# An eight-core transformer layer: one 64 KB store issued by ScalarE instead of SyncE, and two groups of products exchanged on TensorE

## The chip, the cores and the metric

The kernel runs on the 8 cores of one Trainium2 chip. Each core works on 2 of the 16 sequences, without any exchange between cores. The metric is device time in microseconds of the slowest core, as the median of several executions.

## What is computed

The reference is one pre-layernorm layer: retention-like attention with a decay per head, then a mixture of experts. The change touches only the last step, the sum over the experts:

```
x = x + attention(layernorm(x))                     # x: (16, 512, 128)
xf = layernorm(x)
logits = xf @ router_w;  probs = softmax(logits)    # 8 experts
topw, topi = top_k(probs, 2);  combine = scatter of topw at topi
h  = silu(einsum('nd,edf->nef', xf, w1))
ye = einsum('nef,efd->ned', h, w2)
routed = einsum('ne,ned->nd', combine, ye)
shared = sigmoid(xf @ shared_gate_w) * (silu(gate) * up @ shared_down)
x = x + routed + shared
```

All 8 experts are computed for every token; the weights `combine` are zero for six of them. The shared expert counts as a ninth (number 8).

## The kernel before

Every engine has its instructions written out by hand, in one fixed order, and engines wait for each other through semaphores. A sequence has 512 tokens, in 4 tiles of 128; tile (s, t) is tile t of sequence s. In the last phase the work per tile is: TensorE multiplies each expert's hidden values by its `w2` (`down`), 9 products of 128x128x128 in float32, each of them two instructions on TensorE. The products of a tile are made in groups, each group in a PSUM bank of its own and with one semaphore step when it is done. `GROUPS` lists the experts of the three groups: (0,1,2,3), (4,5), (6,7,8). The first two are weighed and added up by VectorE (`combine`, line 984: even experts onto `res`, odd ones onto `accs`), in steps of one instruction per expert. The third is weighed by ScalarE (`weigh`, line 647) into three slots of `accs`. GpSimd then adds four slots of `accs` to two (line 482), to one (484), and to `res` (486), in `total`, and gives the step `pool_out`. SyncE waits for it and issues the store of the tile.

The last tile, (1,3), goes another way. Its experts 6 to 8 are multiplied early and weighed by ScalarE (line 655), GpSimd adds them up in `total_last` (lines 493 and 495), and its experts 0 to 5 come one by one at the very end of TensorE's program. VectorE adds them and closes the tile itself (line 988, `dve_out`).

So at the end of the program tile (1,2) is finished by GpSimd and tile (1,3) by VectorE, and SyncE stores both, in this order, 64 KB each, with `store_tile` (line 417). The three stores ahead of them (`store`, line 413) take 128 KB each. SyncE's program ends with a wait for all stores (line 434). ScalarE issues one DMA only, a load of 64 KB at the start (line 544).

Which bank a group uses is set by `PSUM_PLAN`, a list of uses of each bank in order; before a group is written, `claim` waits for what frees the use before it in that bank (`freed`).

Of the kernel before, what the change touches and what calls it, by code (L numbers as in the profile page):

```python
# [9 lines left out]
SEQ = BATCH // NCORES  # L10
H, HD = 16, 8
E = 8
P = 128
NT = T // P
# [8 lines left out]
GROUPS = [(0, 1, 2, 3), (4, 5), (6, 7, 8)]  # L23
LAST_GROUPS = [(6, 7, 8), (0,), (1,), (2,), (3,), (4,), (5,)]
# [17 lines left out]
    (0, 0, 2), (1, 1, 1),  # L42
)
WARM_UP = 15
LAST = (SEQ - 1, NT - 1)


WARM_BANK = 7
# [8 lines left out]
     ("up", 0, 2), ("out", 1, 0), ("down", 0, 0, 0), ("down", 0, 1, 2), ("up", 1, 3), ("up", 1, 6), ("down", 0, 3, 2),  # L57
     ("down", 1, 2, 0), ("down", 1, 3, 6)],
# [3 lines left out]
     ("down", 1, 0, 2), ("down", 1, 3, 1)],  # L62
    [("kv", 0, 1), ("u", 0, 1), ("x", 1, 1), ("s", 1, 0, 1), ("s", 1, 1, 0), ("y", 1, 0, 0), ("gm", 1), ("up", 0, 6),
# [1 line left out]
    [("s", 0, 0, 0), ("y", 0, 0, 0), ("kv", 1, 1), ("s", 1, 1, 3), ("up", 0, 1), ("out", 1, 1), ("down", 0, 0, 2),  # L65
     ("up", 1, 2), ("up", 1, 5), ("down", 0, 3, 1), ("down", 1, 1, 1), ("down", 1, 3, 4)],
    [("s", 0, 0, 1), ("qk", 1, 0), ("y", 0, 1, 0), ("y", 1, 1, 1), ("up", 0, 8), ("up", 1, 0), ("down", 0, 2, 1),
     ("down", 1, 0, 0), ("down", 1, 2, 1)],
]


def weighted_on_pool(s, p, g):
    return (s, p, g) in POOL_SCORES


def pool_scores(s, p, g):

    return sum(at <= (s, p, g) for at in POOL_SCORES)


def dve_scores(s, p, g):

    groups = [(r, u, f) for r in range(SEQ) for u in range(HALVES) for f in range(NQ) if not weighted_on_pool(r, u, f)]
    return sum(at <= (s, p, g) for at in groups)


def groups(s, t):

    return LAST_GROUPS if (s, t) == LAST else GROUPS


def down_count(s, t, g):

    return (s * NT + t) * len(GROUPS) + (g if (s, t) == LAST else g + 1)

# [7 lines left out]
def preln_layer_kernel(nc, x_d, wqkv_d, wo_d, w1_d, w2_d, rw_d, gn_d, decay_d, ident_d, mats_d, sel_d, out_d):  # L103
# [3 lines left out]
    ACT = mybir.ActivationFunctionType  # L107
# [3 lines left out]
    out_v = out_d.rearrange("b (h p n) c -> b p h n c", p=P, n=2)  # L111

    ctx = ExitStack()
    with ctx:
        def sb(name, shape, dt=f32):
            return ctx.enter_context(nc.sbuf_tensor(name, shape, dt))

        def sem(name):
            return ctx.enter_context(nc.semaphore(name))
# [56 lines left out]
        res = sb("res", [P, SEQ, NT, C])  # L176
# [23 lines left out]
        accs = sb("accs", [P, 3, 4, C])  # L200
# [5 lines left out]
        def place(*use):  # L206

            return next((b, uses.index(use)) for b, uses in enumerate(PSUM_PLAN) if use in uses)

        def bank(*use):  # L210
            return banks[place(*use)[0]]

        def tile(v, t):
            return v[:, t * P:t * P + P]
# [52 lines left out]
        out_stored = sem("out_stored")  # L267
# [12 lines left out]
        pe_down = sem("pe_down")  # L280
# [18 lines left out]
        act_moe = sem("act_moe")  # L299
        act_last = sem("act_last")  # L300
# [30 lines left out]
        dve_moe = sem("dve_moe")  # L331
# [34 lines left out]
        def moe_base(s, t):  # L366

            return (s * NT + t) * 6

        def tile_summed(s, t):  # L370

            return (dve_out, 1) if (s, t) == LAST else (pool_out, s * NT + t + 1)

        def freed(what, s, *at):

            if what == "x":
                return [(dve_xlo, 2 * s + at[0] + 1)]
            if what == "qk":
                return [(dve_q, 2 * s + at[0] + 1), (dve_k, 2 * s + at[0] + 1)]
            if what == "kv":  # L380
                return [(dve_kt, 2 * s + at[0] + 1)]
            if what == "s":
                return [(act_s, pool_scores(s, *at)) if weighted_on_pool(s, *at) else (dve_s, dve_scores(s, *at))]
            if what == "u":
                return [(dve_state, 2 * s + at[0] + 1)]
            if what == "y":
                return [(act_yn, 2 * s + 2) if at[0] else (dve_y, 2 * s + 1)]
            if what == "gm":
                return [(gn_mean, s + 1)]
            if what == "out":  # L390
                return [(dve_x1, 2 * s + at[0] + 1)]
            if what == "x2":
                return [(act_x2, 2 * s + at[0] + 1)]
            if what == "lg":
                return [(act_lg, s + 1)]
            if what == "up":
                n = at[0]
                return [(dve_up, s + 1) if n == UP else (act_silu, s * SILUS + max(n, 1))]
            t, g = at
            if (s, t) == LAST:  # L400
                return [(dve_moe, moe_base(s, t) + g) if g else (act_last, 3)]
            return [(dve_moe, moe_base(s, t) + (4, 6)[g]) if g < 2 else (act_moe, (s * NT + t) * 3 + 3)]

        block = ctx.enter_context(nc.Block())

        @block.sync
        def _(sp):
            def load(dst, src, loaded):
                sp.dma_start(dst, src).then_inc(loaded, 16)

            def store(s, h):
                sp.wait_ge(*tile_summed(s, 2 * h + 1))
                sp.dma_start(out_v[s][:, h], res[:, s, 2 * h:2 * h + 2]).then_inc(out_stored, 16)

            def store_tile(s, t):
                sp.wait_ge(*tile_summed(s, t))
                sp.dma_start(out_v[s][:, t // 2, t % 2], res[:, s, t]).then_inc(out_stored, 16)

            load(xin[:, 0, 0:2], x_v[0][:, 0], x_loaded[0])
            load(xin[:, 0, 2:4], x_v[0][:, 1], x_loaded[1])  # L420
            load(wqkv[:], wqkv_d, wqkv_loaded)
            load(mats[:], mats_d, mats_loaded)
            load(xin[:, 1].rearrange("p (h n) c -> p h n c", n=2), x_v[1], x_loaded[2])
            load(state_decay[:], decay_d.rearrange("p (n c) -> p n c", c=CHUNK), tables_loaded)
            sp.wait_ge(x_loaded[2], 16)
            load(w1, w1_d, w1_loaded)
            for dst, src in ((avg8, sel_d), (gnp, gn_d), (wo, wo_d), (rw, rw_d), (w2, w2_d)):
                load(dst[:], src, ffn_loaded)
            store(0, 0)
            store(0, 1)  # L430
            store(1, 0)
            store_tile(1, 2)
            store_tile(1, 3)
            sp.wait_ge(out_stored, 16 * 5)

        @block.gpsimd
        def _(pool):
# [50 lines left out]
            def total_last():  # L488

                s, t = LAST  # L490
                acc = accs[:, 2]
# [39 lines left out]
        def _(act):  # L531
            def copy(out, in_):
                return nc.scalar.activation(out, in_, ACT.Copy)  # L533
# [5 lines left out]
            def wqkv_high():  # L539
                act.wait_ge(wqkv_loaded, 16)  # L540
                copy(wqkv_hi[:], wqkv[:]).then_inc(act_whi, 1)

            def load_ident():
                nc.scalar.dma_start(ident[:], ident_d).then_inc(ident_loaded, 16)

# [93 lines left out]
                nc.scalar.activation(out, bank("up", s, n)[:, :], ACT.Silu).then_inc(act_silu, 1)  # L639

            def weigh(s, t):
                act.wait_ge(pe_down, down_count(s, t, 2))
                act.wait_ge(dve_route, (s + 1) * ROUTE)
                if s * NT + t >= 2:
                    act.wait_ge(pool_out, s * NT + t - 1)
                for n, e in enumerate(GROUPS[2]):
                    nc.scalar.activation(accs[:, t % 2, n, :], tile(bank("down", s, t, 2), n), ACT.Copy,  # L647
                                         scale=cw[:, s, t, e:e + 1]).then_inc(act_moe, 1)

            def weigh_last():  # L650
                s, t = LAST
                act.wait_ge(pe_last, 1)
# [84 lines left out]
            weigh_last()  # L737
            weigh(1, 1)
            weigh(1, 2)

        @block.vector
        def _(dve):
# [223 lines left out]
            def combine(s, t, g):  # L966

                dve.wait_ge(pe_down, down_count(s, t, g))
                dve.wait_ge(dve_route, (s + 1) * ROUTE)
                last = (s, t) == LAST  # L970
                beside = accs[:, 2, 2, :] if last else accs[:, t % 2, 3, :]
                for n, e in enumerate(groups(s, t)[g]):
                    y, w = tile(bank("down", s, t, g), n), cw[:, s, t, e:e + 1]
                    acc = beside if e % 2 else res[:, s, t, :]
                    if last and e < 2:
                        dve.wait_ge(*((act_last, 3) if e else (pool_last, 2)))
                    if e >= 2:
                        dve.wait_ge(dve_moe, moe_base(s, t) + e - 1)
                    if e == 1 and not last:
                        if s * NT + t >= 2:  # L980
                            dve.wait_ge(pool_out, s * NT + t - 1)
                        nc.vector.tensor_scalar(acc, y, w, None, ALU.mult).then_inc(dve_moe, 1)
                    else:
                        nc.vector.scalar_tensor_tensor(acc, y, w, acc, ALU.mult, ALU.add).then_inc(dve_moe, 1)  # L984
# [134 lines left out]
            combine(1, 1, 0)  # L1119
            combine(1, 1, 1)  # L1120
            combine(1, 2, 0)
            combine(1, 2, 1)
            combine(1, 3, 1)
            combine(1, 3, 2)
            combine(1, 3, 3)
# [380 lines left out]
```

## Time and profile before

| | |
|---|---|
| median of 3 runs | 76.06 us (75.95 to 76.16) |
| the profiled execution | 75.23 us |
| span of its slowest core | 73.3 us (cores: 72.8 to 73.3 us) |
| TensorE busy | 65.9 us, 90% of the span, 827 matmul instructions |
| VectorE, ScalarE, GpSimd busy | 75%, 56%, 47% |
| granted clock of TensorE in the page's 40 slices | 9 tenths or more in every one |

The time of an execution is longer than the span, which runs from the first to the last instruction of a core. Times in the rows below are from the start of the span of the slowest core, core 1. In a timeline row the first number is the start, the second the busy time, then the engine, the line and the operation, the tiles written and read, and how many instructions the row merges; the square bracket has the engine's idle time before it, and what ended it. SPq and ACTq are the sequencers of SyncE and ScalarE, where they issue DMAs.

### The profile page before, as it was taken

The page shows a single profiled execution, that of the slowest core. Times are in us where ns is not written, and L with a number is a line of the kernel's source. Part 1 is how long each engine was busy: PE and PEld are TensorE (multiplying, and loading weights), DVE is VectorE, ACT ScalarE, POOL GpSimd, SP SyncE. Part 2 cuts the span into 40 slices and gives each one's busy share as a digit, 9 for nine tenths or more (in the row PEclk, how much of TensorE's full clock was granted, in tenths as well). Part 3 has the DMA queues.
Part 4 walks back from the last instruction along what each step waited for, and adds up shares of the span by engine and source line. Part 5 has one row for each costly group of instructions (what it writes and reads, how often), then busy time and mean ns, then how long its engine had stood idle before and what let it go on. Part 6 is the DMA issues. An engine that isn't in the chain of part 4 may idle for free.

```text
span 73.2 us, 2221 instructions; the slowest of 8 cores (72.8 to 73.3 us)
## 1 busy us (share of the span) xinstructions
PE 65.9 (90%) x827; PEld 54.0 (74%) x827; DVE 55.2 (75%) x237; ACT 40.6 (56%) x111; POOL 34.6 (47%) x50
## 2 busy tenths in 40 slices
PE   3997999989999589999799999999999999999800
PEld 2444996766786576786498889989988889999700
DVE  1393899999959969799869289894999960894940
ACT  6204299919664489220746998346657389454400
POOL 6433055994996097643003005200485008879850
PEclk9999999999999999999999999999999999999999
DMA  0968477700000000000000000000000200020022
GB/s 7 205 132 254 106 285 170 274 0 4 9 0 9 0 0 0 13 0 0 0 9 0 0 0 0 0 0 4 9 0 0 72 0 0 0 72 0 0 76 72
DMA packets 2730, 3.26 MB, mean 45 GB/s; under 512 B 544, under 2 KB 2464, under 8 KB 2720
## 3 DMA queue, kind: packets, MB, share of 16 engines
q1 hardware_dynamic: 2576, 3.06, 15.4%
q8 instruction: 6, 0.10, 0.6%
q10 hardware_dynamic: 144, 0.07, 0.3%
q14 instruction: 4, 0.03, 0.2%
HBM read 2.60 MB, written 0.52 MB: 43 GB/s over the span
## 4 chain that ended last, share of the span: by engine, by line
PE 70%; DVE 11%; DMA 6%; ACT 3%; issue 2%; POOL 2%; SPq 1%; POOLq 1%; ACTq 0%
PE bank L1334 20%; PE bank L1142 7%; DMA wqkv<-in_wqkv 6%; PE bank L1143 6%; PE bank L1144 6%; PE bank L1243 5%; PE bank L1270 5%; PE bank L1286 3%; PE bank L1200 3%; PE bank L1216 3%; PE bank L1300 2%; PE bank L1172 2%; PE bank L1311 2%; PE bank L1163 2%; DVE kt L813 1%
## 5 line engine op out<-in xcount | busy, mean ns | idle before, releaser
L1334 PEld LDWEIGHTS bank<-w,hh 128*128 128x128 f32 x144 | 17.4, 192 | 0.6
L1334 PE MATMUL bank<-w,hh 128*128 128x128 f32 x144 | 17.8, 275 | 0.0
L639 ACT ACTIVATE hh<-bank 128x512 f32<-128x512 f32 x16 | 9.2, 602 | 3.8 <-PE bank L1144 3.6
L984 DVE SCALAR_TENSOR_TENSOR res<-bank,cw,res 128x128 f32<-128x128 f32 x24 | 8.1, 339 | 3.6 <-PE bank L1334 3.6
L482 POOL TENSOR_TENSOR accs<-accs 128x256 f32<-128x256 f32 x7 | 5.1, 729 | 11.0 <-DVE accs L984 6.2
L465 POOL TENSOR_TENSOR sm<-sm,mats 128x512 f32<-128x512 f32 x7 | 8.8, 1281 | 1.5 <-ACT sm L533 1.5
L647 ACT ACTIVATE accs<-bank,cw 128x128 f32<-128x128 f32 x21 | 6.2, 369 | 2.7 <-PE bank L1334 2.6
L569 ACT ACTIVATE qbd<-qt,mats 128x256 f32<-128x256 f32 x13 | 6.0, 507 | 1.9 <-DVE qt L791 1.9
L1142 PE MATMUL bank<-x2T_hi,w_hi 128*128 128x512 f32 x16 | 6.9, 434 | 0.0
L1342 PE MATMUL bank<-idle_in 128*128 128x384 bf16 x19 | 5.8, 481 | 1.1 <-DVE idle_in L991 1.1
L1143 PE MATMUL bank<-x2T_lo,w_hi 128*128 128x512 f32 x16 | 6.3, 396 | 0.0
L1144 PE MATMUL bank<-x2T_hi,w_lo 128*128 128x512 f32 x16 | 6.3, 393 | 0.0
L475 POOL TENSOR_TENSOR rs<-ve,mhalf 128x2 f32<-128x2 f32 x4 | 2.8, 698 | 7.1 <-DVE ve L906 7.1
L819 DVE TENSOR_TENSOR sm<-bank,mats 128x512 f32<-128x512 f32 x9 | 6.0, 682 | 0.0
L984 DVE SCALAR_TENSOR_TENSOR accs<-bank,cw,accs 128x128 f32<-128x128 f32 x17 | 5.8, 341 | 0.0
L1342 PEld LDWEIGHTS bank<-idle_in 128*128 128x128 bf16 x19 | 2.5, 135 | 3.4 <-issue 2.2
L1216 PE MATMUL bank<-vbd,kt 128*64 128x64 f32 (+1 forms) x64 | 3.9, 238 | 1.0 <-DVE kt L813 1.0
L1216 PEld LDWEIGHTS bank<-vbd,kt 128*64 128x64 f32 (+1 forms) x64 | 2.8, 134 | 2.6 <-ACT vbd L533 1.1
L1270 PE MATMUL bank<-sm,vbd 64*32 64x128 f32 x256 | 4.6, 273 | 0.1
L470 POOL TENSOR_TENSOR grs<-gve,mhalf 128x1 f32<-128x1 f32 x2 | 1.1, 567 | 7.5 <-DVE gve L882 7.5
L1200 PE MATMUL bank<-qbd,kT 32*64 32x256 f32 x128 | 4.5, 387 | 0.0
L1270 PEld LDWEIGHTS bank<-sm,vbd 64*32 64x32 f32 x256 | 3.6, 105 | 0.7 <-issue 0.5
(119 smaller groups left out, 147.3 us busy)
## 6 DMA issues: line engine op xcount, KB each, us to landing
hh<-in_w SPq DMA_DIRECT2D x1, 640.0 KB, 4.1
w<-in_w SPq DMA_DIRECT2D x1, 576.0 KB, 4.8
out<-res SPq DMA_DIRECT2D x3, 128.0 KB, 1.9
xin<-in_x SPq DMA_DIRECT2D x2, 128.0 KB, 2.5
xin<-in_x SPq DMA_DIRECT2D x1, 256.0 KB, 5.3
state_decay<-in_decay SPq DMA_DIRECT2D x1, 224.0 KB, 5.4
mats<-in_mats SPq DMA_DIRECT2D x1, 200.0 KB, 5.1
wqkv<-in_wqkv SPq DMA_DIRECT2D x1, 192.0 KB, 4.5
```

What stands on the lines that cost most here:

```text
L465: nc.gpsimd.tensor_tensor(weighed(s, p, g), weighed(s, p, g), rep(causal, 2 * HQ), ALU.mult).then_inc(pool_s, 1)
L639: nc.scalar.activation(out, bank("up", s, n)[:, :], ACT.Silu).then_inc(act_silu, 1)
L647: nc.scalar.activation(accs[:, t % 2, n, :], tile(bank("down", s, t, 2), n), ACT.Copy, scale=cw[:, s, t, e:e + 1]).then_inc(act_moe, 1)
L984: nc.vector.scalar_tensor_tensor(acc, y, w, acc, ALU.mult, ALU.add).then_inc(dve_moe, 1)
L1142: nc.tensor.matmul(out, w_hi, x_hi, start=True, stop=False)
L1143: nc.tensor.matmul(out, w_hi, x_lo, start=False, stop=False)
L1144: return nc.tensor.matmul(out, w_lo, x_hi, start=False, stop=True)
L1200: last = nc.tensor.matmul(by_head(out), kT[rows, s, own], qbd[rows, s, :, own], start=True, stop=True)
L1216: ins = nc.tensor.matmul(out.rearrange("p (q j d) -> p q j d", q=2, j=PAIRS), kt[keys, s, n, rows], diag_of(s, n, r, half), start=start, s ...
L1270: last = nc.tensor.matmul(by_head(bank("y", s, p, c)[rows, (t % 2) * PAIRED:(t % 2) * PAIRED + PAIRED]), vbd[keys, s, t, j, rows], weighed ...
L1334: mm = nc.tensor.matmul(tile(bank("down", s, t, g), n), tile(hh[:, s, e, :], t), tile(w2, e), start=True, stop=True)
L1342: nc.tensor.matmul(banks[WARM_BANK][:, 0:3 * P], idle_in[:, 0:P], idle_in[:], start=True, stop=True)
```

## The change

Tile (1,2) gets an order of groups of its own, `LATE_GROUPS`: ScalarE's group (6,7,8) is now its second, VectorE's (4,5) its third. Its store is taken from SyncE's program and put behind ScalarE's last weigh. The other edits follow from that: the two groups keep the banks that they had (the numbers in `PSUM_PLAN` are exchanged), `freed` looks at which experts a group has, and `weigh` looks up its group's number.

```
-LAST = (SEQ - 1, NT - 1)
+LAST, LATE = (SEQ - 1, NT - 1), (SEQ - 1, NT - 2)
+LATE_GROUPS = [(0, 1, 2, 3), (6, 7, 8), (4, 5)]
...
-    return LAST_GROUPS if (s, t) == LAST else GROUPS
+    return LAST_GROUPS if (s, t) == LAST else LATE_GROUPS if (s, t) == LATE else GROUPS
...
-            if (s, t) == LAST:
-                return [(dve_moe, moe_base(s, t) + g) if g else (act_last, 3)]
-            return [(dve_moe, moe_base(s, t) + (4, 6)[g]) if g < 2 else (act_moe, (s * NT + t) * 3 + 3)]
+            own = groups(s, t)[g]
+            if E in own:
+                return [(act_last, 3) if (s, t) == LAST else (act_moe, (s * NT + t) * 3 + 3)]
+            return [(dve_moe, moe_base(s, t) + own[-1] + 1)]
...
-            store_tile(1, 2)
             store_tile(1, 3)
             sp.wait_ge(out_stored, 16 * 5)
...
+            def store_late():
+                s, t = LATE
+                act.wait_ge(*tile_summed(s, t))
+                nc.scalar.dma_start(out_v[s][:, t // 2, t % 2], res[:, s, t]).then_inc(out_stored, 16)
...
             def weigh(s, t):
-                act.wait_ge(pe_down, down_count(s, t, 2))
+                g = groups(s, t).index(GROUPS[2])
+                act.wait_ge(pe_down, down_count(s, t, g))
...
             weigh(1, 1)
             weigh(1, 2)
+            store_late()
...
             combine(1, 2, 0)
-            combine(1, 2, 1)
+            combine(1, 2, 2)
             combine(1, 3, 1)
```

On TensorE, at the end of the program, the groups of tile (1,2) stand like this before. Bank 2 has its experts 0 to 3, bank 7 its experts 4 and 5, bank 3 its experts 6 to 8; the rows behind are the first two single experts of tile (1,3). A name in brackets is a semaphore that the row waits for.

```order
L1334 MATMUL bank2<-w2,hh 128x128 [waits act_moe]
L1334 MATMUL bank2<-w2,hh 128x128 x3
L1334 MATMUL bank7<-w2,hh 128x128 [waits dve_moe]
L1334 MATMUL bank7<-w2,hh 128x128
L1334 MATMUL bank3<-w2,hh 128x128 [waits dve_moe]
L1334 MATMUL bank3<-w2,hh 128x128 x2
L1334 MATMUL bank4<-w2,hh 128x128 [waits act_moe]
L1334 MATMUL bank5<-w2,hh 128x128 [waits dve_moe]
```

And with the change, where line 1334 has become 1342:

```order
L1342 MATMUL bank2<-w2,hh 128x128 [waits act_moe]
L1342 MATMUL bank2<-w2,hh 128x128 x3
L1342 MATMUL bank3<-w2,hh 128x128 [waits dve_moe]
L1342 MATMUL bank3<-w2,hh 128x128 x2
L1342 MATMUL bank7<-w2,hh 128x128 [waits dve_moe]
L1342 MATMUL bank7<-w2,hh 128x128
L1342 MATMUL bank4<-w2,hh 128x128 [waits act_moe]
L1342 MATMUL bank5<-w2,hh 128x128 [waits dve_moe]
```

The three products for bank 3 now stand ahead of the two for bank 7. Nothing else has moved on TensorE.

On ScalarE the end of the program before is the weighing of tiles (1,3) (bank 0), (1,1) (bank 1) and (1,2) (bank 3):

```order
L655 ACTIVATE accs<-bank0,cw 128x128 [waits dve_route,pe_last]
L655 ACTIVATE accs<-bank0,cw 128x128 x2
L647 ACTIVATE accs<-bank1,cw 128x128 [waits pool_out,dve_route,pe_down]
L647 ACTIVATE accs<-bank1,cw 128x128 x2
L647 ACTIVATE accs<-bank3,cw 128x128 [waits pool_out,dve_route,pe_down]
L647 ACTIVATE accs<-bank3,cw 128x128 x2
```

With the change one row stands behind them:

```order
L662 ACTIVATE accs<-bank0,cw 128x128 [waits dve_route,pe_last]
L662 ACTIVATE accs<-bank0,cw 128x128 x2
L654 ACTIVATE accs<-bank1,cw 128x128 [waits pool_out,dve_route,pe_down]
L654 ACTIVATE accs<-bank1,cw 128x128 x2
L654 ACTIVATE accs<-bank3,cw 128x128 [waits pool_out,dve_route,pe_down]
L654 ACTIVATE accs<-bank3,cw 128x128 x2
L547 DMA out<-res 128x128 [waits pool_out]
```

The store is the last thing in ScalarE's program, behind its last weigh, and on SyncE only the store that waits for `dve_out` is left behind the three large ones.

## Rows read from the trace of the kernel before

**Rows 1.** The cores: span, and mean granted TensorE clock.

```profile
core 1: 73.3 us, clock 1.000
```

**Rows 2.** The chain that ended last, core 1, in order of time: start, us, what.

```profile
60.56 7.38 PE bank L1334 x66
...
70.22 0.49 POOLq L114
```

**Rows 3.** Timeline of the last microseconds, core 1: VectorE, ScalarE, GpSimd, SyncE.

```profile
66.85 0.35 DVE L984 SCALAR_TENSOR_TENSOR res<-bank,cw,res 128x128 f32<-128x128 f32 x1 [0.95 <-PE bank L1334]
...
67.89 0.34 DVE L984 SCALAR_TENSOR_TENSOR res<-bank,cw,res 128x128 f32<-128x128 f32 x1
67.96 0.88 ACT L647 ACTIVATE accs<-bank,cw 128x128 f32<-128x128 f32 x3 [1.13 <-PE bank L1334]
68.15 0.34 DVE L984 SCALAR_TENSOR_TENSOR accs<-bank,cw,accs 128x128 f32<-128x128 f32 x1
68.28 0.46 POOL L486 TENSOR_TENSOR res<-res,accs 128x128 f32<-128x128 f32 x1
...
68.92 0.72 POOL L482 TENSOR_TENSOR accs<-accs 128x256 f32<-128x256 f32 x1 [0.19 <-ACT accs L647]
...
69.70 0.34 DVE L984 SCALAR_TENSOR_TENSOR accs<-bank,cw,accs 128x128 f32<-128x128 f32 x1
69.73 0.46 POOL L484 TENSOR_TENSOR accs<-accs 128x128 f32<-128x128 f32 x1
70.08 0.29 DVE L988 TENSOR_TENSOR res<-res,accs 128x128 f32<-128x128 f32 x1
70.26 0.45 POOL L486 TENSOR_TENSOR res<-res,accs 128x128 f32<-128x128 f32 x1
70.74 0.81 SPq L417 DMA_DIRECT2D out<-res  x2
```

**Rows 4.** The two stores of line 417, 64 KB each: issue time, time to landing.

```profile
L417 SPq DMA_DIRECT2D out<-res x2: 333/382/430, 70.7 to 71.1; - x2
...
DMA to landing us min/median/max: 1.7/1.7/1.8
```

**Rows 5.** SyncE's waits over the whole span: total, times, longest.

```profile
SPq L114 <- DMA out<-res: 1.3, 1, 1.3
```

**Rows 6.** Timeline of GpSimd: two adds that don't depend on each other.

```profile
65.57 0.46 POOL L486 TENSOR_TENSOR res<-res,accs 128x128 f32<-128x128 f32 x1
65.99 0.45 POOL L493 TENSOR_TENSOR accs<-accs 128x128 f32<-128x128 f32 x1
```

**Rows 7.** Timeline, 51.9 to 56.1: small VectorE adds, and GpSimd adds beside.

```profile
51.97 0.18 DVE L941 TENSOR_TENSOR m<-mats,ix 128x32 f32<-128x32 f32 x1
...
52.20 0.74 POOL L482 TENSOR_TENSOR accs<-accs 128x256 f32<-128x256 f32 x1 [6.01 <-DVE accs L984]
...
53.02 0.50 POOL L484 TENSOR_TENSOR accs<-accs 128x128 f32<-128x128 f32 x1
...
53.11 0.45 DVE L943 TENSOR_TENSOR m<-mats,ix 128x32 f32<-128x32 f32 x1
...
55.58 0.46 POOL L486 TENSOR_TENSOR res<-res,accs 128x128 f32<-128x128 f32 x1
...
55.63 0.46 DVE L945 TENSOR_TENSOR m<-m 128x32 f32<-128x32 f32 x1
```

**Rows 8.** Stretches of the end: length, engines' busy time, clock, DMA share, GB/s.

```profile
71.20:72.00 0.80, 0.00 (x0) 0.00 (x0) 0.00 (x0) 0.00 (x0) 0.00 (x0) 1.00 0.28 83
72.00:72.50 0.50, 0.00 (x0) 0.00 (x0) 0.00 (x0) 0.00 (x0) 0.00 (x0) 1.00 0.45 130
```

**Rows 9.** The three stores of line 413, 128 KB each, core 1.

```profile
DMA to landing us min/median/max: 2.0/2.0/2.2
```

**Rows 10.** ScalarE's only DMA, the load of line 544: issue time, landing.

```profile
L544 ACTq DMA_DIRECT2D ident<-in_ident x1: 379/379/379, 0.9 to 0.9; - x1
...
DMA to landing us min/median/max: 2.7/2.7/2.7
```

More of the change, by code:

```diff
@@ L67 @@
     [("s", 0, 0, 1), ("qk", 1, 0), ("y", 0, 1, 0), ("y", 1, 1, 1), ("up", 0, 8), ("up", 1, 0), ("down", 0, 2, 1),
-     ("down", 1, 0, 0), ("down", 1, 2, 1)],
+     ("down", 1, 0, 0), ("down", 1, 2, 2)],
 ]
@@ L646, in weigh @@
                 for n, e in enumerate(GROUPS[2]):
-                    nc.scalar.activation(accs[:, t % 2, n, :], tile(bank("down", s, t, 2), n), ACT.Copy,
+                    nc.scalar.activation(accs[:, t % 2, n, :], tile(bank("down", s, t, g), n), ACT.Copy,
                                          scale=cw[:, s, t, e:e + 1]).then_inc(act_moe, 1)
```

2 rows, old and new, of the table PSUM_PLAN are left out of this document.

## The prediction

> **What bounds the kernel now.** I read the cores first: core 1 is the longest, at full granted clock [rows 1], and the eight spans lie within 0.5 us. A gain has to come on every core, and the same instructions run on each. The chain that ended last says where the end comes from: TensorE without a gap from 60.56 (66 passes in 7.38 us), then ScalarE's weighing and GpSimd's adds, the last in a row that ends at 70.71 [rows 2]. One 128x128 product is two passes, so it costs 2 x 7.38 / 66 = 0.224 us.
>
> The timeline of the last 7 us shows why [rows 3]. Names: A is tile (1,2), the last but one; B is tile (1,3), the last. VectorE takes A's experts 0 to 3 from 66.85, experts 4 and 5 at 67.89 and 68.15, then all six of B in steps of (69.70 - 68.15) / 6 = 0.26, and B's closing add at 70.08, done at 70.37. ScalarE gets A's experts 6 to 8 only at 67.96, after 1.13 us of waiting for TensorE; that is 5 products behind VectorE's 66.85 (66.85 + 5 x 0.224 = 67.97). GpSimd has been free for 0.19 us when ScalarE's third result lets it start A's sum at 68.92; its last add ends at 70.26 + 0.45 = 70.71. SyncE then issues A's store at 70.74, and B's behind it: the pair takes 0.81 and the second issue 0.43, so B's starts at 70.74 + 0.81 - 0.43 = 71.12 [rows 3, 4]. B was ready at 70.37 and has stood 0.75 us behind A's store. It lands 1.75 us after its issue (between 1.7 and 1.8) [rows 4], at 72.87; SyncE's last wait of 1.3 us from 71.55 gives the same [rows 5]. The remaining 0.4 us up to 73.27 are the program's end. So the end is: ready time of A, plus the issue of A's store (0.38), plus one landing.
>
> **Part 1: A's experts 6 to 8 ahead of 4 and 5 on TensorE.** Nothing is added; three products pass two.
> - ScalarE starts 2 x 0.224 = 0.45 earlier, at 67.51, and is done at 68.39. It has been idle since before, so nothing delays it.
> - Experts 4 and 5 come 3 products later: ready at 67.97 where VectorE took them at 67.89. VectorE's row of adds has no gap from there on, so the 0.08 runs through to B's last add: 70.16 for 70.08. Expert 5 of A then ends at 68.15 + 0.08 + 0.34 = 68.57.
> - GpSimd needs three things for A's sum: ScalarE (68.39, plus the 0.08 that lay between 68.84 and 68.92), VectorE (68.57, plus the same 0.08: 68.65) and itself. Its previous add starts at 68.28 and an independent one can follow 0.42 later (65.57 to 65.99) [rows 6], at 68.70. GpSimd itself is now last, with VectorE only 0.05 behind. So the sum starts 68.92 - 68.70 = 0.22 earlier, not 0.45, and ends at 70.49.
>
> **A price inside part 1.** B's closing add has both inputs in SBUF and would start at 70.16, inside GpSimd's last add (70.04 to 70.49). Before, it began 0.11 before the end of GpSimd's middle add and took 0.29, undisturbed. Two earlier places show the pair: a small VectorE add with two SBUF inputs takes 0.18 while GpSimd is idle (its next add, at 52.20, ends 6 us of waiting), but 0.45 and 0.46 when it starts 0.09 and 0.05 after a GpSimd add; both end 0.04 to 0.05 after that add's end (53.56 against 53.52, 56.09 against 56.04) [rows 7]. The same happens here. The held add ends 0.04 after 70.49, plus 0.29 - 0.18 = 0.11 because it is the longer one: 70.64, where 70.45 would be undisturbed. The bounds are nothing (70.45), and GpSimd's full end before it starts (70.49 + 0.04 + 0.29 = 70.82). I take 70.64, as the rows are of the same kind of instruction beside the same GpSimd adds.
>
> The Trainium skill, "SBUF — State Buffer", "Who interferes with whom", states it harder: a VectorE instruction with two SBUF inputs and a GpSimd one that reads SBUF exclude each other, and the second to issue blocks fully until the first finishes. By that sentence B's closing add would end at 70.82 and not 70.64. The trace agrees that it is held, but ends so close behind GpSimd's (0.04, when the add alone takes 0.18) that part of it must lie inside.
>
> **Part 2: A's store on ScalarE's queue.** SyncE loses one issue and one wait on GpSimd; ScalarE gains the same behind its last weigh, with nothing queued behind it but its program's end. SyncE now waits only for VectorE.
> - ScalarE issues A's store 0.03 after GpSimd's end (as 70.71 to 70.74 was for SyncE): 70.52. It lands about 72.22 at SyncE's 1.7.
> - SyncE issues B's store 0.03 after 70.64: 70.67, where it was 71.12. It lands 1.75 later, at 72.42.
> - Both stores now use the 16 DMA engines at once. Their packets keep the engines busy for 0.28 x 0.8 + 0.45 x 0.5 = 0.45 us together [rows 8], 0.22 each. The second is issued 0.15 after the first, so it can be kept waiting by 0.22 - 0.15 = 0.07. Bounds: none, and landing like one store of 128 KB, 2.0 to 2.2 from its issue [rows 9]. I take 0.05, near the packet arithmetic: 72.47.
> - How long a store from ScalarE's queue takes to land, no row shows. Its only transfer is a 64 KB load at the very start, 0.38 to issue and 2.7 to landing, amid the other loads [rows 10]. The low bound is SyncE's 1.7 [rows 4], the high one 2.7. I take 1.7: same size, same quiet end.
>
> The Trainium skill, "DMA: Bandwidth & Descriptors", "Issuing engines are not separate DMA queues", says that transfers started by different engines run on the same 16 DMA engines and interleave, and that a second issuing engine saves only the sequencer's time to start one. By that sentence the second queue saves at most the 0.38 between the two issues, less what interleaving costs: the sum would be 0.38, or with all of the 0.22 of packets paid, 0.16.
>
> **Sum.** Last landing 72.87 before, 72.47 after: 0.40. Span 73.27 to 72.87; the profiled execution's 75.23 to 74.83. The median of the runs shown is 76.06, 0.83 above the profiled one; what lies around the span is untouched, so I carry the difference over: 75.66.
>
> **Rivals.**
> 1. *ScalarE's queue lands late.* A's store takes the 2.7 of its one row: 70.52 + 2.7 = 73.22, 0.35 behind the present 72.87, so 76.41, slower. It decides from a landing of 72.87 - 70.52 = 2.35 on. For it: 70 us without a transfer on this queue. Against it: that row is a load in the crowded start. Chance 0.07.
> 2. *Neither hold nor sharing.* B's add ends at 70.45, SyncE issues at 70.48 and ScalarE's 70.52 is last: 72.27, gain 0.60, 75.46. Against it: rows 7 repeat. Chance 0.15.
> 3. *B's add waits out GpSimd's.* It ends at 70.82, is issued at 70.85 and lands at 72.60: gain 0.27, 75.79. Against it: both held adds of rows 7 end too soon after GpSimd's. Chance 0.10. (It is the rule of the Trainium skill, "SBUF — State Buffer", "Who interferes with whom", taken at its word.)
> 4. *The two stores land as one of 128 KB.* 70.52 plus 2.0 to 2.2 is 72.52 to 72.72: gain 0.15 to 0.35, 75.71 to 75.91. For it: the same bytes on the same engines. Against it: each store's own packets fill only 0.22. Chance 0.12. (The Trainium skill, "DMA: Bandwidth & Descriptors", "Issuing engines are not separate DMA queues", lets the two interleave.)
> 5. *The new order on TensorE does nothing for GpSimd*, because VectorE's 0.05 margin is gone. Then GpSimd ends up to 0.22 later, B's add is not held and B's store leaves at 70.48, A's at 70.74: 72.49, gain 0.38, 75.68. The time is that of the forecast; only the trace differs. Chance 0.08.
>
> My own sum has 0.48. The queue alone would bring nearly all of the 0.40; the 0.22 that TensorE's order gives GpSimd is mostly returned by the held add.
>
> **How the numbers follow.** A measurement of this kernel can tell about 0.3% (0.23 us) from no change. Forecast, rivals 2 and 5 are faster by more than that (0.71), rival 3 just so (0.06 of its 0.10), rival 4 in half its span (0.06): 0.83, of which I take 0.04 off to the middle since a forecast of 0.40 is less than twice the bound. Faster 0.79, same 0.15, slower 0.06. The range goes from rival 2 less 0.06 for the runs' scatter, 75.40, past the end of rival 4, 75.91, to 76.05; rival 1 stays outside.
>
> **What would show it.** In the profile after: ScalarE's last weigh after some 0.7 us of idleness instead of 1.13; GpSimd's last sum starting 0.42 after the add before it, with no idle time; B's closing add taking about 0.48 instead of 0.29; ScalarE's issue ahead of SyncE's, 0.15 apart; both landing 1.7 to 1.8 after issue. A store on ScalarE's queue that takes over 2.1 us, or a GpSimd that still ends at 70.7, would make the forecast's working wrong.

## The result, and the profile after

The changed kernel is faster: ratio 0.9956 to the kernel before, with a 95% interval of 0.9936 to 0.9976. On the 75.91 us that the kernel before took over 10 runs this is 0.33 us less; forecast was 0.40. (The median over all runs of the changed kernel is 75.72 us; it holds three disturbed executions, which the ratio leaves out.)

The cores of the profiled execution lie further apart than those of before.

```profile
core 1: 72.6 us, clock 0.994
core 2: 73.7 us, clock 1.000
core 4: 73.6 us, clock 0.995
```

To compare, I take from each core the **stretch**: from the start of VectorE's first weighed add of tile (1,2), which waits for TensorE, to the end of the span. The spans to two digits are the ends of a window over all of a trace, here core 1 before and core 2 after (length, then the engines' busy time).

```profile
0.00:73.27 73.27, 65.67 (x827) 53.71 (x827) 55.18 (x237) 40.61 (x111) 34.60 (x50) 1.00 0.16 44
```

```profile
0.00:73.66 73.66, 66.28 (x827) 54.09 (x827) 55.47 (x237) 40.60 (x111) 34.59 (x50) 1.00 0.17 44
```

Before, the stretch is 73.27 - 66.85 = 6.42 on core 1 [rows 3], but 6.30 to 6.33 on six cores (6.45 on core 0), and 6.31 in the median of the eight. Core 1 is thus not typical of its end. After, the timeline of the slowest core, core 2, answers to [rows 3] as follows (start, busy time, engine and line).

```profile
67.79 0.35 DVE L992 SCALAR_TENSOR_TENSOR res<-bank,cw,res 128x128 f32<-128x128 f32 x1 [0.95 <-PE bank L1342]
...
68.45 0.88 ACT L654 ACTIVATE accs<-bank,cw 128x128 f32<-128x128 f32 x3 [0.68 <-PE bank L1342]
...
69.22 0.46 POOL L487 TENSOR_TENSOR res<-res,accs 128x128 f32<-128x128 f32 x1
...
69.66 0.73 POOL L483 TENSOR_TENSOR accs<-accs 128x256 f32<-128x256 f32 x1
...
70.46 0.46 POOL L485 TENSOR_TENSOR accs<-accs 128x128 f32<-128x128 f32 x1
...
71.00 0.45 POOL L487 TENSOR_TENSOR res<-res,accs 128x128 f32<-128x128 f32 x1
71.10 0.50 DVE L996 TENSOR_TENSOR res<-res,accs 128x128 f32<-128x128 f32 x1
71.48 0.35 ACTq L547 DMA_DIRECT2D out<-res  x1
71.62 0.33 SPq L419 DMA_DIRECT2D out<-res  x1
```

Counted from 67.79 (and from 66.85 before), the reader can see:

| step | before | forecast | after |
|---|---|---|---|
| ScalarE starts weighing (1,2) | 1.11 | 0.66 | 0.66 |
| GpSimd starts its sum | 2.07 | 1.85 | 1.87 |
| GpSimd's last add ends | 3.86 | 3.64 | 3.66 |
| closing add starts, takes | 3.23, 0.29 | 3.31, 0.48 | 3.31, 0.50 |
| closing add ends | 3.52 | 3.79 | 3.81 |
| issues of the stores | 3.89, 4.27 | 3.67, 3.82 | 3.69, 3.83 |

GpSimd's sum follows its add before with no idle time in the brackets. The closing add starts inside GpSimd's last add and ends 0.15 behind its end, as forecast. The chain that ended last, in order of time, no longer runs through GpSimd at its end [rows 2]. It now runs through VectorE and the held add:

```profile
70.72 0.35 DVE accs L992
71.07 0.02 issue
71.10 0.50 DVE res L996
```

The stretch after is 5.88 to 5.91 us on five cores, but 6.26, 6.09 and 6.05 on three (cores 4, 6 and 7); the median is 5.90, 0.41 less than before. The DMAs of two cores' ends, by issue line with the time to landing, first core 5 (5.89), then core 4 (6.26), show at which step those are late.

```profile
out<-res ACTq DMA_DIRECT2D x1, 64.0 KB, 1.6
out<-res SPq DMA_DIRECT2D x1, 64.0 KB, 1.7
```

```profile
q14 instruction: 1, 0.01, 2.6%
...
out<-res ACTq DMA_DIRECT2D x1, 64.0 KB, 1.6
out<-res SPq DMA_DIRECT2D x1, 64.0 KB, 2.0
```

The steps up to the issues are alike on both; the second store lands late. On core 4 one instruction fetch (q14) fell into this window of 3.6 us, and took 0.026 x 16 x 3.6 = 1.5 us of one DMA engine. The other cores have such a fetch too, of 0.5 to 0.8 us (core 6: 0.007 x 16 x 4.6 = 0.5), and cores 6 and 7 are late with one no longer than those of the cores on time.

What the DMA engines moved shows more. These rows give GB/s in slices of 0.05 us from SyncE's issue on, first for core 5 (on time), then for core 6 (late).

```profile
GB/s 20 20 20 20 0 0 0 0 0 0 0 0 0 41 133 256 276 308 267 307 307 256 226 103 92 51 0 0 0 0 0 0 0 0 0 0 0 0 0 0
```

```profile
GB/s 0 0 0 0 0 0 0 0 0 0 0 0 0 0 123 205 297 307 287 277 277 287 267 195 93 10 0 0 0 0 0 0 0 0 0 0 0 0 0 0
```

On both, the last packets fall in the slice that ends at 1.30; the landing comes at 1.7 on core 5 and at 1.9 on core 6. So on core 6 the packets are on time and only the landing behind them is late. Core 7 is like core 6. On core 4 the packets also go on for 0.2 longer.

### The profile page after: what moved, and what is told of

It is laid out like the page before. It is cut to its first block, busy times and chain, and to the rows that moved or that the text cites. A ratio compares the mean times of both kernels' runs of the same rounds, so it can differ in the third digit from the quotient of the medians.

```text
span 73.6 us, 2221 instructions; the slowest of 8 cores (72.6 to 73.7 us)
## 1 busy us (share of the span) xinstructions
PE 65.4 (89%) x827; PEld 53.6 (73%) x827; DVE 55.4 (75%) x237; ACT 40.7 (55%) x111; POOL 34.6 (47%) x50
## 4 chain that ended last, share of the span: by engine, by line
PE 72%; DVE 12%; DMA 7%; issue 2%; ACT 2%; SPq 1%
PE bank L1342 22%; DMA wqkv<-in_wqkv 7%; PE bank L1150 7%; PE bank L1151 6%; PE bank L1152 6%; PE bank L1251 5%; PE bank L1278 5%; PE bank L1294 3%; PE bank L1208 3%; PE bank L1224 3%; PE bank L1308 2%; PE bank L1180 2%; PE bank L1319 2%; PE bank L1171 2%; DVE kt L821 1%
## 5 line engine op out<-in xcount | busy, mean ns | idle before, releaser
L1350 PE MATMUL bank<-idle_in 128*128 128x384 bf16 x19 | 5.1, 440 | 1.1 <-DVE idle_in L999 1.1
```

The source lines that it names most:

```text
L1350: nc.tensor.matmul(banks[WARM_BANK][:, 0:3 * P], idle_in[:, 0:P], idle_in[:], start=True, stop=True)
```

## The experiments

My theory was: the end is the later of the two issues plus one landing; the second queue brings 0.38, and TensorE's order brings GpSimd 0.22, of which the held add takes most back. The rival was that TensorE's order brings the gain and a second queue little. Each ratio below is to the kernel before, run on the same chip in the same group of runs, with its 95% interval. The groups are: queue_only, order_only, sync_swapped and closing_in_psum (before: 75.64 us); changed_again, queue_again, split_pair and one_store (75.62); split_held, split_again, queues_exchanged and before_again (75.58). "Stretch" gives the median of the eight cores of the profile.

**Each half by itself.** First only the queue (labelled queue_only): the order of the groups on TensorE is the old one.

```
-            store_tile(1, 2)
             store_tile(1, 3)
...
             weigh(1, 2)
+            store_late()
```

> The kernel before with only the store of tile (1,2) moved to ScalarE's queue; TensorE's order as before. All times as in the trace of before, core 1. My theory (the end is the later of the two issues plus one landing): the last tile's store leaves at 70.40, tile (1,2)'s at 70.74 instead of the last tile's at 71.12, so the stretch from VectorE's first add of tile (1,2) to the end of the span, 6.3 us in the median of the cores, shrinks by 0.38; about 75.5 us for 75.9. VectorE's closing add takes 0.29, since GpSimd's last add begins after it. Rival (the gain comes from TensorE's order, and a second queue only interleaves): at most 0.16 less, 75.75.

Measured: 0.9926 (0.9905 to 0.9947), stretch 5.86. The timeline of its slowest core:

```profile
67.50 0.35 DVE L989 SCALAR_TENSOR_TENSOR res<-bank,cw,res 128x128 f32<-128x128 f32 x1 [0.95 <-PE bank L1339]
...
68.62 0.88 ACT L651 ACTIVATE accs<-bank,cw 128x128 f32<-128x128 f32 x3 [1.12 <-PE bank L1339]
...
70.73 0.29 DVE L993 TENSOR_TENSOR res<-res,accs 128x128 f32<-128x128 f32 x1
70.92 0.45 POOL L485 TENSOR_TENSOR res<-res,accs 128x128 f32<-128x128 f32 x1
71.05 0.33 SPq L417 DMA_DIRECT2D out<-res  x1
71.40 0.35 ACTq L545 DMA_DIRECT2D out<-res  x1
```

The last tile's store leaves at 3.55 and tile (1,2)'s at 3.90, where the later one left at 4.27 before. The closing add starts 0.19 ahead of GpSimd's last one, and takes 0.29. No core lands late (stretches 5.85 to 5.88). The stretch is 0.45 shorter than before: 0.37 by the earlier last issue, and the rest because the last store ends the span 1.96 after its issue instead of 2.04 (medians: 5.86 - 3.90, 6.31 - 4.27). The queue alone gives as much as the whole change, or more.

Then only the order (order_only), the changed kernel with the store back on SyncE:

```
+            store_tile(1, 2)
             store_tile(1, 3)
...
             weigh(1, 2)
-            store_late()
```

> The changed kernel with the store of tile (1,2) put back on SyncE ahead of the last one; TensorE's new order stays. My theory: GpSimd ends 0.22 earlier, both stores leave SyncE 0.22 earlier, the stretch shrinks by 0.22, about 75.7 us for 75.9. The closing add takes 0.50 as in the changed kernel, but costs nothing, since the last store waits behind SyncE's issue until 0.25 after it. Rival (the order brings the whole gain): 0.4 less, 75.5. Second rival (VectorE's later adds eat it up): no gain, 75.9.

Measured: 0.9983 (0.9964 to 1.0002), 0.13 us, not clear of no change; but the stretch is 6.09, 0.22 shorter. Its slowest core:

```profile
70.55 0.45 POOL L488 TENSOR_TENSOR res<-res,accs 128x128 f32<-128x128 f32 x1
70.65 0.50 DVE L996 TENSOR_TENSOR res<-res,accs 128x128 f32<-128x128 f32 x1
71.03 0.81 SPq L419 DMA_DIRECT2D out<-res  x2
```

The add is held here too, and it costs nothing: it ends at 71.15, and the last store waits behind the other until 71.03 + 0.38 = 71.41. So the hold has a price only once the queue no longer hides it. The rival is out: the order alone brings 0.22 of the 0.41 in the stretch, and its interval ends at 0.9964, above the 0.9947 that the rival asked for.

**Is it the second queue, or the place in the first?** sync_swapped changes nothing but SyncE's order:

```
-            store_tile(1, 2)
             store_tile(1, 3)
+            store_tile(1, 2)
```

> The kernel before with its last two stores exchanged on SyncE: the last tile's first, tile (1,2)'s second. My theory (it matters only that a finished tile doesn't stand behind an unfinished one): issues at 70.40 and 70.77 instead of 70.74 and 71.12, 0.35 less, about 75.55 us for 75.9, nearly all of what the second queue gives. Rival (a second issuing engine is needed): no gain, 75.9.

Measured: 0.9946 (0.9919 to 0.9972), stretch 5.96 (5.94 to 5.96).

```profile
67.50 0.35 DVE L984 SCALAR_TENSOR_TENSOR res<-bank,cw,res 128x128 f32<-128x128 f32 x1 [0.95 <-PE bank L1334]
...
70.91 0.45 POOL L486 TENSOR_TENSOR res<-res,accs 128x128 f32<-128x128 f32 x1
71.05 0.81 SPq L417 DMA_DIRECT2D out<-res  x2
```

The finished tile goes first at 3.55; its issue (0.33) is all but over when GpSimd ends at 71.36, and the second one starts about 3.93. Two exchanged lines on one queue give 0.35 of the 0.45 us of stretch that the second queue gives. The rest is 0.03 of later issue and 0.07 behind it (5.96 - 3.93 = 2.03 from the last issue to the end, for 1.96 with the second queue). By their times the two can't be told apart, as the intervals overlap.

**The hold.** closing_in_psum is the changed kernel with the closing add reading one operand from PSUM; the rest of the bank is not in use then.

```
+            def closing():
+                return tile(bank("down", SEQ - 1, NT - 2, 2), 3)
...
+                        out = closing() if last and e == 5 else acc
-                        nc.vector.scalar_tensor_tensor(acc, y, w, acc, ALU.mult, ALU.add).then_inc(dve_moe, 1)
+                        nc.vector.scalar_tensor_tensor(out, y, w, acc, ALU.mult, ALU.add).then_inc(dve_moe, 1)
...
-                nc.vector.tensor_tensor(res[:, s, t, :], res[:, s, t, :], accs[:, 2, 2, :],
+                nc.vector.tensor_tensor(res[:, s, t, :], res[:, s, t, :], closing(),
```

> The changed kernel, but VectorE's last weighed add writes its result to a free quarter of a PSUM bank, and the closing add reads it there: it has one SBUF input instead of two. My theory (the closing add is held by GpSimd's add through its second SBUF input): it takes about 0.34 from 0.10 after the start of GpSimd's last add, ends some 0.1 before it does now and SyncE's store leaves with ScalarE's or ahead of it; the stretch is 0.10 to 0.14 shorter than in the changed kernel (5.9 in the median of the cores), about 75.4 us for 75.9. Rival (the add is long for another reason, as the semaphores or the write side): still 0.50, same time as the changed kernel, 75.5 to 75.6.

Measured: 0.9953 (0.9931 to 0.9975), stretch 5.87; 5.79 on the best core, where the changed kernel's best has 5.88.

```profile
67.34 0.35 DVE L997 SCALAR_TENSOR_TENSOR res<-bank,cw,res 128x128 f32<-128x128 f32 x1 [0.95 <-PE bank L1347]
...
70.55 0.45 POOL L487 TENSOR_TENSOR res<-res,accs 128x128 f32<-128x128 f32 x1
70.65 0.29 DVE L1001 TENSOR_TENSOR res<-res,bank 128x128 f32<-128x128 f32 x1
70.97 0.33 SPq L419 DMA_DIRECT2D out<-res  x1
71.03 0.35 ACTq L547 DMA_DIRECT2D out<-res  x1
```

The same add at the same place beside the same GpSimd add takes 0.29 instead of 0.50. So the hold comes from the second SBUF input; the rival is out. SyncE's store leaves at 3.63 instead of 3.83, and the last issue is now ScalarE's at 3.69. The expected 0.10 to 0.14 came on the best core only (0.09): the two stores are now 0.06 apart, four cores have 5.92 to 6.05, the median is 0.03 shorter, and the time can't be told from the changed kernel's.

**The changed kernel and the queue alone, side by side.** Both are repeated unchanged.

> The changed kernel once more, to stand beside the queue alone on one chip. Stretch = from VectorE's first add of tile (1,2) to the end of the span, median of the cores: 6.34 us before, 5.92 in the changed kernel, 5.855 with the queue alone. Theory: TensorE's order brings the last issue 0.06 forward, and two stores landing at the same time give it back on some cores, so the changed kernel is 0.05 to 0.15 us slower than the queue alone (ratio to before 0.994 to 0.996). Rival (the difference between the two measurements was the chip's): both the same ratio within 0.001.

> The queue alone once more, on the same chip as the changed kernel. Theory: ratio to before 0.992 to 0.994, both stores landing 1.5 to 1.6 us after issue on every core, stretch 5.80 to 5.90 on all eight. Rival (noise): the same time as the changed kernel.

Measured: the changed kernel 0.9966 (0.9945 to 0.9988), the queue alone 0.9942 (0.9921 to 0.9963); stretches 5.88 (two cores 6.00 and 6.09) and 5.87 (5.85 to 5.89). Twice the queue alone came out 0.002 to 0.003 ahead. The intervals overlap, so I call it likely, not shown.

**A better order.** split_pair keeps the add in PSUM and puts expert 4 ahead of ScalarE's group, expert 5 behind it, in a bank of its own.

```
-LATE_GROUPS = [(0, 1, 2, 3), (6, 7, 8), (4, 5)]
+LATE_GROUPS = [(0, 1, 2, 3), (4,), (6, 7, 8), (5,)]
...
-            combine(1, 2, 2)
+            combine(1, 2, 1)
+            combine(1, 2, 3)
...
             down(1, 2, 2)
+            down(1, 2, 3)
```

> The changed kernel with the closing add reading PSUM, and tile (1,2)'s order on TensorE as expert 4, experts 6 to 8, expert 5 (expert 5 in a bank of its own). Theory: ScalarE's group comes 0.22 earlier than before instead of 0.45, which is still enough for GpSimd (68.70 in the times of before), and VectorE loses nothing: expert 5 is ready at 67.97 and wanted at 68.15. The last tile's store leaves 0.08 earlier than with the closing add in PSUM alone, 0.12 ahead of the other; the last issue stays where it is. If only the last issue counts, the time is that of the kernel with the closing add in PSUM, 0.995; if the distance between the two stores counts, the cores with a late landing get fewer and it is 0.05 to 0.1 us faster. Rival: GpSimd starts later than 0.42 after its add before, and the time is 0.05 to 0.1 us longer.

Measured: 0.9935 (0.9908 to 0.9961), stretch 5.71 (5.70 to 5.73). The first issue is 3.56 and the last 3.68; ScalarE's wait is 0.90, and GpSimd still starts with no idle time.

```profile
67.75 0.35 DVE L997 SCALAR_TENSOR_TENSOR res<-bank,cw,res 128x128 f32<-128x128 f32 x1 [0.95 <-PE bank L1348]
...
68.64 0.89 ACT L654 ACTIVATE accs<-bank,cw 128x128 f32<-128x128 f32 x3 [0.90 <-PE bank L1348]
...
71.31 0.33 SPq L419 DMA_DIRECT2D out<-res  x1
71.43 0.35 ACTq L547 DMA_DIRECT2D out<-res  x1
```

The same order with the add reading SBUF twice is split_held. Its diff to split_pair takes `closing()` out again.

> The order expert 4, experts 6 to 8, expert 5 on TensorE, with the closing add reading SBUF twice again. In the times of before the closing add would start at 70.08, 0.04 after GpSimd's last add at 70.04. Theory (whichever of the two starts first holds the other off): the closing add is held and takes 0.5, the last tile's store leaves 3.84 after VectorE's first add of tile (1,2), as in the changed kernel, and the time is the changed kernel's, ratio to before 0.996. Rival (a hold needs more overlap, or the reader of more partitions wins): the add takes 0.29, the store leaves at 3.55, the time is that of the order with the add in PSUM, 0.9935.

Measured: 0.9956 (0.9936 to 0.9977), stretch 5.87.

```profile
67.15 0.35 DVE L992 SCALAR_TENSOR_TENSOR res<-bank,cw,res 128x128 f32<-128x128 f32 x1 [0.95 <-PE bank L1343]
...
70.34 0.45 POOL L487 TENSOR_TENSOR res<-res,accs 128x128 f32<-128x128 f32 x1
70.37 0.57 DVE L996 TENSOR_TENSOR res<-res,accs 128x128 f32<-128x128 f32 x1
70.83 0.35 ACTq L547 DMA_DIRECT2D out<-res  x1
70.97 0.33 SPq L419 DMA_DIRECT2D out<-res  x1
```

The add starts 0.03 behind GpSimd's and takes 0.57, twice its 0.29. It again ends 0.15 behind GpSimd's end, so starting earlier wins nothing, and the 0.08 that this order saves VectorE is lost. The repetition of split_pair:

> The order expert 4, experts 6 to 8, expert 5 with the closing add reading PSUM once more, for its interval. Theory: stretch 5.7, no late landing, ratio to before 0.992 to 0.994; it beats the changed kernel by 0.002 to 0.003. Rival (a lucky run): 0.995 to 0.996.

Measured: 0.9924 (0.9896 to 0.9951), stretch 5.73, with 5.83 and 5.87 on two cores, so late landings are not gone for good. It is the best kernel with the queue alone (0.9935 and 0.9924 against 0.9926 and 0.9942); the two times can't be told apart, though the stretch is 0.14 to 0.15 shorter than the queue alone's.

**The landings.** one_store replaces the two stores of closing_in_psum by one of 128 KB on SyncE.

```
-            store_tile(1, 3)
-            sp.wait_ge(out_stored, 16 * 5)
+            sp.wait_ge(*tile_summed(1, 2))
+            store(1, 1)
+            sp.wait_ge(out_stored, 16 * 4)
...
-            store_late()
```

> The changed kernel with the closing add reading PSUM and one store of 128 KB by SyncE for both tiles, in place of one of 64 KB on each queue. It measures what one landing of 128 KB costs against two of 64 KB at once. Theory: issue at 3.70 after VectorE's first add of tile (1,2), landing 1.95 later as the stores of line 413 did before (2.0), stretch 6.0 to 6.1 against 5.8 to 6.05; ratio to before 0.996 to 0.998. Rival (two stores at once cost the same as one of both): the time of the kernel with the closing add in PSUM, 0.995.

Measured: 0.9964 (0.9940 to 0.9988), stretch 5.85 with 5.79 to 6.06. The stretch answers as the rival had it: the same as with two stores at once (5.79 to 6.05). The time lies in the range of the theory, but its interval holds the rival's 0.995 too. Three cores are late with a single store. The landing of one of 128 KB, issued at 3.69, took 1.7 on core 3 and 2.0 on core 6:

```profile
out<-res SPq DMA_DIRECT2D x1, 128.0 KB, 1.7
```

```profile
out<-res SPq DMA_DIRECT2D x1, 128.0 KB, 2.0
```

queues_exchanged has tile (1,2) stored by SyncE and the last one by ScalarE; otherwise it is the changed kernel.

```
-            store_tile(1, 3)
+            store_tile(1, 2)
...
-                s, t = LATE
+                s, t = LAST
```

> The changed kernel with the two stores exchanged between the queues: tile (1,2) by SyncE, the last tile by ScalarE. Theory (the two queues land alike): same issue times, 3.70 and 3.84, same stretch of 5.9, ratio to before 0.996. Rival (ScalarE's queue lands later than SyncE's): the stretch is 0.1 or more longer, since the later store is now ScalarE's.

Measured: 0.9947 (0.9925 to 0.9969). The issues are at 3.69 and 3.84. Four cores have 5.85 to 5.88, as expected, but four have 6.05 to 6.13; the median is 5.97. Time to landing of ScalarE's store on core 2, then on core 1:

```profile
DMA to landing us min/median/max: 1.6/1.6/1.6
```

```profile
DMA to landing us min/median/max: 1.9/1.9/1.9
```

On four cores ScalarE's queue is as quick as SyncE's, so it isn't slow in itself; on the other four the later store is late, as SyncE's was in the changed kernel. I count a core as late when its stretch is over 0.1 longer than the shortest of the same profile. With the two stores 0.06 to 0.15 apart, 15 of 56 cores are late (the changed kernel 3 and, repeated, 2; closing_in_psum 4; split_pair 0 and, repeated, 2; split_held 0; queues_exchanged 4), 9 of them by over 0.2. With 0.35 or more between them (before twice, order_only, sync_swapped, the queue alone twice) 2 of 48 are, none by over 0.2. So the nearness of the stores goes with it; that it is the cause is not shown, as the count runs from 0 to 4 of 8 at nearly the same distance, and one_store has three late cores with one store alone.

The late cores are mostly neighbours: 6 and 7 of the changed kernel beside core 4, 2 and 3 in changed_again, 2, 3, 6 and 7 in closing_in_psum, 6 and 7 in split_again, 0, 1, 4 and 5 in queues_exchanged, and 0 and 1 of the kernel before. No run tests what joins such a pair, and what makes one core late and not the next stays open: neither the queue nor the 0.06 or 0.15 decides it.

**What the time adds to the stretch.** before_again is the kernel before, unchanged.

> The kernel before, unchanged, to see how much of the time's scatter lies ahead of the stretch that the change touches. Theory: stretch 6.3 to 6.45 on every core, while VectorE's first add of tile (1,2) starts anywhere in a microsecond, with the arrival of the projection weights. Rival: the stretch itself scatters.

Measured: 1.0005 (0.9986 to 1.0024), stretch 6.28 to 6.36. ScalarE's first use of the projection weights, and VectorE's first add of tile (1,2), first on core 6, then on core 4:

```profile
6.56 0.52 ACT L533 ACTIVATE wqkv_hi<-wqkv 128x384 fp32r<-128x384 f32 x1 [4.34 <-DMA wqkv<-in_wqkv]
...
67.28 0.35 DVE L984 SCALAR_TENSOR_TENSOR res<-bank,cw,res 128x128 f32<-128x128 f32 x1 [0.95 <-PE bank L1334]
```

```profile
5.50 0.53 ACT L533 ACTIVATE wqkv_hi<-wqkv 128x384 fp32r<-128x384 f32 x1 [3.28 <-DMA wqkv<-in_wqkv]
...
66.23 0.35 DVE L984 SCALAR_TENSOR_TENSOR res<-bank,cw,res 128x128 f32<-128x128 f32 x1 [0.95 <-PE bank L1334]
```

The load arrives 1.06 earlier on core 4, and the add comes 1.05 earlier; the stretches are alike (6.29 and 6.28). On six of the eight cores the add comes 60.64 to 60.73 behind that use, so there the scatter is made by a load that this change doesn't touch. On cores 1 and 2 the load arrives early (5.80 and 5.52) and the add comes 61.40 and 61.35 behind it; something else delays them by 0.7.

## Why the prediction was right, and where it was off

- **What bounds the kernel**: right. The ready time of tile (1,2), the issue in front, and one landing set the end; sync_swapped shows the middle term by itself. That the cheap cure lay in the order on one queue, the prediction did not see.
- **TensorE's order**: right in each of its times. ScalarE came 0.45 earlier, GpSimd 0.20, bound by itself. Alone it shortened the stretch by 0.22.
- **The held add**: right, and shown by taking its second SBUF input away (0.50 to 0.29). The bound that lets it start only after GpSimd's end (3.97 after VectorE's first add) did not come about: it ended at 3.81. By the Trainium skill, "SBUF — State Buffer", "Who interferes with whom", the second of the two blocks fully until the first finishes. The trace agrees that it waits, but its end lies only 0.15 behind GpSimd's, less than the 0.29 it takes alone. So either the wait ends before GpSimd's add does, or that add's record ends late; no run tells the two apart.
- **The issues**: right, 3.69 and 3.83 for 3.67 and 3.82.
- **The landing, 1.75 us**: mis-sized. I took it from core 1, whose stores landed in 1.7 to 1.8 [rows 4], and core 1 was one of the two late cores of its profile. Its two stores on a typical core, core 2 of the kernel before:

```profile
DMA to landing us min/median/max: 1.5/1.6/1.6
```

- **A queue at rest**: a term that the sum did not have. A store right behind another on its queue takes 0.43 to issue, one on a queue at rest 0.33 to 0.35. From the last issue to the end of the span it is 2.01 to 2.04 for the first kind (order_only, sync_swapped) and 1.95 to 1.98 for the second (the queue alone), so this is worth 0.06 to 0.07.
- **Sharing, 0.05, at most 0.07 by packets**: about right on the cores that are on time. The last issue is 2.04 to 2.06 from the end on the five of the changed kernel, and 2.00 to 2.04 on the four of queues_exchanged, where the queue alone has 1.95 to 1.98: 0.05 to 0.08 for stores 0.15 apart. With 0.06 between them (closing_in_psum, best cores) it is 2.09 to 2.12, so the nearer the dearer, as the packet arithmetic has it. The late landings are another thing: on cores 6 and 7 the packets were on time, and the prediction had no term for them. They cost 0.17 to 0.38 on three cores, and as the metric is the slowest core, they count.
- **The total**: in the median of the cores the stretch fell by 0.41, by 0.43 of issue less 0.02 behind it, as the queue at rest and the sharing all but cancel. On core 1, for which the 0.40 was worked out, it fell by 0.51 (6.42 to 5.91), since its late landing was gone. The measured time fell by 0.33, with an interval of 0.18 to 0.49. That these come so close to 0.40 is in part luck.
- **"The queue alone would bring nearly all"**: right, and not strong enough. It brought 0.45 of stretch where I had 0.38, and nothing measured shows that TensorE's order, as the change has it, adds to it.
- **Rivals**: the late queue (rival 1) is out, since ScalarE's store lands in 1.6 to 1.7. Rival 2 is out by the add's 0.50, rival 3 by its end at 3.81. Rival 4 had the mechanism in part: two stores 0.06 apart end the kernel as one of 128 KB does, but that one takes 1.7 to 2.0, not 2.0 to 2.2. GpSimd's margin (rival 5) held.

## What to carry to other kernels

Put the stores of a program's end in the order in which their tiles are finished, before taking a second queue: two exchanged lines on one queue shortened the stretch by 0.35 us, where the whole change did by 0.41. When a change advances an engine, look at what now starts beside it: the add that ran all but alone before came under GpSimd's and gave back what the new order had won, until one operand lay in PSUM. And compare the same late stretch on all cores, not the slowest core alone: core 1 of the kernel before had a late landing of its own. Keeping the last two stores apart goes with fewer late landings here, though it is not shown to be the cause.

## What the runs showed of the hardware that I had not expected

- A 128x128 VectorE add with two SBUF inputs ends 0.15 us behind the GpSimd add beside it, whether it starts 0.10 or 0.03 behind that one's start (0.50 and 0.57 for 0.29 alone).
- Two 64 KB stores 0.06 to 0.15 us apart: 15 of 56 cores late by 0.12 to 0.38 us; 0.35 us or more apart: 2 of 48, by 0.12 and 0.15. A late landing can come behind packets that are on time (core 6 of the changed kernel: last packets 1.30 after the issue as on core 5, landing at 1.9 for 1.7).
- One store of 128 KB ends the kernel no later than two of 64 KB 0.06 us apart (stretch 5.85 and 5.87), and has late cores too (3 of 8).
